# The first batch's gate work moved one attention unit earlier, its normalisation to ScalarE and its gate steps behind the last sum

### What is the reference?

```python
# per batch: x 256x128, context 1601x128, 16 query heads, 4 key/value heads, D = 64
x = x + tanh(g_xattn) * xattn(layernorm(x), ctx)     # rope, relative bias, mask, softmax, Wo
xn = layernorm(x)                                    # the gate work starts here
probs = softmax(xn @ gate_w.T)                       # 8 experts
top_w, top_i = top_k(probs, 2); top_w /= top_w.sum() + 1e-9
h = gelu(xn @ w1 + b1); out_all = h @ w2 + b2        # all 8 experts
x = x + tanh(g_ffn) * (out_all[top_i] * top_w).sum()
```

### What was edited?

The first batch's statistics, turn, gate product and the gate's exponential go from unit 7 to unit 6. The normalisation goes from VectorE to ScalarE, as x * rstd + shift, with shift = -mean * rstd made by three small ScalarE operations. The gate's 21 top-2 steps, of which 10 stood between VectorE's last sums and 11 behind them, all stand behind the last sum now: 8 in front of the last denominator's reciprocal and 13 behind it. In unit 7 the output projection of unit 6 is at step 10 and not 8.

```diff
-GATE_STEPS = {9: (0, 1), 10: (2,)}
-GATE_REST = (3, 4)
...
-CTX_UNIT, FRONT_UNIT = 1, UNITS - 1
+CTX_UNIT, FRONT_UNIT = 1, UNITS - 2
...
-OUT_STEP = (11,) * (UNITS - 1) + (8,)
+OUT_STEP = (11,) * (UNITS - 1) + (10,)
...
 @block.scalar
+            def tokens_normalised():
+
+                act.wait_ge(s["rope_ps"], ROUNDS * PAIRS)
+                act.wait_ge(s["v_ps"], VROUNDS * B)
+                act.wait_ge(s["ln_rstd"], 2)
+                for j in range(QT):
+                    act.activation(shift[:, j:j + 1], mv[:, j, 0:1], ACT.Copy, scale=rstd[:, j:j + 1]).then_inc(s["ln_shift"], 1)
+                act.wait_ge(s["ln_shift"], QT)
+                act.activation(shift[:, 0:QT], shift[:, 0:QT], ACT.Copy, scale=-1.0).then_inc(s["ln_shift"], 1)
+                act.wait_ge(s["ln_shift"], QT + 1)
+                for j in range(QT):
+                    last = act.activation(xn_second[:, j, :], X[:, j, :], ACT.Identity, bias=shift[:, j:j + 1],
+                                          scale=rstd[:, j:j + 1])
+                last.then_inc(s["xn_up"], 1)
...
                     if u == FRONT_UNIT:
                         if t == 1:
                             rstd_of(0, QT, 2)
-                        if t == 4:
+                        if t == 3:
+                            tokens_normalised()
+                        if t == 6:
                             tokens_out(0)
-                        if t == 8:
+                        if t == 9:
                             gate_exp(0)
...
 @block.tensor
-                    if u == FRONT_UNIT and t == 4:
+                    if u == FRONT_UNIT and t == 5:
                         turn_tokens(0)
-                    if u == FRONT_UNIT and t == 6:
+                    if u == FRONT_UNIT and t == 7:
                         gate_logits(0)
...
 @block.vector
                         if t == 0:
                             dve.wait_ge(s["y_up"], HKV)
                             token_variance(0, QT, TT, 2)
-                        if t == 2:
-                            token_norm(0, QT, 2)
-                        if t == 4:
+                        if t == 6:
                             turned_low(0, M, 2)
-                        if t == 7:
+                        if t == 9:
                             gate_start(0)
+                    if u == UNITS - 1:
                         if t in DVE_SUMS[1:]:
                             last_sums(t)
-                        if t in GATE_STEPS:
-                            for part in GATE_STEPS[t]:
-                                gate_weights(0, part)
             last_u = UNITS - 1
-            for part in GATE_REST:
+            for part in (0, 1):
                 gate_weights(0, part)
             last_denominator()
+            for part in (2, 3, 4):
+                gate_weights(0, part)
```

More of the change, by code:

```diff
@@ L172, in flamingo_block @@
         rstd = sb("rstd", [128, TT])
+        shift = sb("shift", [128, QT])
         gates_in = sb("gates_in", [128, 2])
@@ L239, in flamingo_block @@
             ctx_hi ctx_lo wk_hi wk_lo wq_hi wq_lo wq1_up wq1_lo wv_hi wv_lo
-            ln_stats ln_mv ln_var ln_log ln_rstd xn_up xt_ps xt_hi xt_lo
+            ln_stats ln_mv ln_var ln_log ln_rstd ln_shift xn_up xt_ps xt_hi xt_lo
             rope_ps rope_mul rope_two rope_add k_hi direct_up k_lo q_hi q_lo v_ps v_sb
```

### What does the profiler show before the change?

The page is one execution under the profiler, slowest core; times in us unless marked ns, Lnnn a source line. Parts: engine busy times, 40 slices in busy tenths (PEclk is TensorE's granted clock), DMA queues, the critical chain, the costliest instruction groups (busy, mean ns, idle before and its releaser), DMA issues.

```text
span 409.6 us, 5893 instructions; the slowest of 8 cores (404.5 to 409.6 us)
## 1 busy us (share of the span) xinstructions
PE 378.6 (92%) x2016; PEld 175.0 (43%) x2016; DVE 279.7 (68%) x702; ACT 194.1 (47%) x269; POOL 279.0 (68%) x142
## 2 busy tenths in 40 slices
PE   0568879999999999999999999999999979999997
PEld 0343433432344334443442333233233213589996
DVE  6788778877695969377958786774874817743422
ACT  4263333345533543464426344533644566877541
POOL 9165157987999898768778987998799896220000
PEclk9988589999999999999999999999999989999999
DMA  6857910525400360304005405404101010000000
GB/s 149 238 188 156 279 49 2 156 79 119 154 2 1 80 195 0 80 0 155 0 1 137 140 17 164 154 3 159 46 2 48 4 52 2 2 0 2 14 2 13
DMA packets 13525, 31.17 MB, mean 76 GB/s; under 512 B 2052, under 2 KB 3342, under 8 KB 13496
## 3 DMA queue, kind: packets, MB, share of 16 engines
q1 hardware_dynamic: 13496, 30.80, 25.8%
HBM read 22.72 MB, written 0.33 MB: 56 GB/s over the span
## 4 chain that ended last, share of the span: by engine, by line
PE 84%; DVE 7%; DMA 4%; issue 2%; ACT 2%; SPq 1%; POOL 0%; DVEq 0%; ACTq 0%
PE op L835 25%; PE pa L786 12%; PE st L810 11%; PE st L815 10%; PE pa L925 7%; PE mp L736 3%; DMA arena<-in_rope_k 3%; PE mp L737 2%; PE mp L738 2%; PE mp L851 2%; PE mp L862 2%; PE st L736 2%; PE st L737 1%; PE st L738 1%; PE st L786 1%
## 5 line engine op out<-in xcount | busy, mean ns | idle before, releaser
L467 POOL TENSOR_TENSOR esum<-esum,E 128x1024 f32<-128x1024 f32 (+1 forms) x83 | 195.4, 2354 | 22.0 <-ACT E L595 14.2
L595 ACT ACTIVATE E<-st 128x1024 f32<-128x1024 f32 (+1 forms) x104 | 106.2, 1022 | 156.9 <-PE st L815 80.9
L835 PE MATMUL op<-E,V 128*64 128x512 f32 (+1 forms) x416 | 112.5, 624 | 0.0
L1102 DVE TENSOR_REDUCE pm<-pa 128x1 f32<-128x481 f32 x112 | 68.4, 651 | 10.0 <-PE pa L786 8.6
L810 PE MATMUL st<-Q,K 66*128 66x512 f16 (+1 forms) x208 | 73.7, 383 | 1.5 <-DMA Q<-mT 0.8
L786 PE MATMUL pa<-K,Q 65*128 65x320 f16 x224 | 73.5, 337 | 1.1 <-DVE pm L1099 0.5
L815 PE MATMUL st<-Q,K 128*128 128x512 f16 (+1 forms) x208 | 67.7, 382 | 0.0
L1099 DVE CUSTOM_DVE_ANT_0 junk<-pa,WB 128x320 f32<-128x320 f32 x112 | 50.8, 488 | 22.2 <-PE pa L786 20.8
L1124 DVE SCALAR_TENSOR_TENSOR st<-WB,anyb,st 128x512 f32<-128x512 f32 (+1 forms) x48 | 48.0, 1017 | 15.5 <-PE st L810 14.6
L786 PEld LDWEIGHTS pa<-K,Q 65*128 65x128 f16 x224 | 21.1, 96 | 66.2 <-DVE pm L1099 34.9
L835 PEld LDWEIGHTS op<-E,V 128*64 128x64 f32 (+1 forms) x416 | 21.4, 136 | 34.4 <-issue 29.4
(11 more groups left out here) (160 smaller groups left out, 481.7 us busy)
## 6 DMA issues: line engine op xcount, KB each, us to landing
WB<-bias_rel SPq DMA_DIRECT2D x8, 1536.0 KB, 7.3
K<-arena SPq DMA_DIRECT2D x23, 200.1 KB, 3.6
Q<-arena SPq DMA_DIRECT2D x23, 128.0 KB, 2.3
stage<-in_w SPq DMA_DIRECT2D x4, 512.0 KB, 3.7
arena<-in_w SPq DMA_DIRECT2D x4, 512.0 KB, 5.4
arena<-in_ctxT SPq DMA_DIRECT2D x2, 512.0 KB, 9.5
arena<-in_rope_k SPq DMA_DIRECT2D x2, 512.0 KB, 12.2
stage<-in_wq SPq DMA_DIRECT2D x2, 512.0 KB, 11.1
```

The costliest lines, as they stand in the source:

```text
L467: pool.tensor_tensor(acc[0:r], acc[0:r], E[0:r, n % ERING, :], ALU.add).then_inc(s["sum_up"], 1)
L595: act.activation(E[0:r, n % ERING, :], stp[n % 2][0:r, :], ACT.Exp).then_inc(s["e_up"], 1)
L835: last = pe.matmul(op[hf * D:hf * D + D, :], V[0:r, b, t, g * D:(g + 1) * D], E[0:r, n % ERING, hf * 512:hf * 512 + 512], start=(t == 0), ...
L1102: dve.tensor_reduce(pm[:, hq, c:c + 1], src, AX.X, ALU.max).then_inc(s["pa_max"], 1)
```

### What were the times without the change?

| what | value |
|---|---|
| time, median of 3 | 411.1 us (410.88 to 411.11) |
| the profiled execution's own time | 411.39 us |
| its span (slowest core, core 0) | 409.6 us |
| TensorE busy | 378.6 us, 92% |
| VectorE, ScalarE, GpSimd busy | 279.7, 194.1, 279.0 us |
| TensorE's share of the chain that ended last | 84% |
| mean granted TensorE clock from 329.2 to 337.7 us (four stretches beside it: 1.00) | 0.80 |

### What happened to the run time?

Run time went down by 0.63%.

| | median | ratio to the kernel before | 95% interval |
|---|---|---|---|
| kernel before | 411.3 us (8 runs) | | |
| changed kernel | 408.98 us (8 runs) | 0.9937 | 0.9910 to 0.9964 |

The kernel became 0.6% faster, about 2.3 to 2.6 us. The profiled execution took 409.19 us, its span is 407.4 us on core 6.

The account below looks back on a forecast made before the run. TensorE was taken to bound the last two attention units. The terms -4.05 + 0.7 + 1.1 + 0.2 gave -2.05 us, with hidden moved work -2.3: 408.8 us predicted, between 406.7 and 411.2.

Parts of the forecast that it names:

- The last unit gets 4.05 us shorter: Last unit: TensorE's 2.55 us idle before the turn and 1.5 us of half clock both go, 4.05 us saved.
- The statistics, moved in front of a bias: Unit before the last: 0.95 us of statistics land ahead of a bias TensorE waits on; 0.7 us counted lost.
- The turn waits 1.1 us in its new place: Unit before the last: ScalarE's normalisation, 1.1 us, pushes the denominator's logarithm, so the turn waits about 1.1 us.
- VectorE's wait for the turned tokens: Unit before the last: VectorE waiting for the turned tokens may cost 0.2 us.
- some tenths of the moved work hide: A few tenths of a us of the moved TensorE work hide in waits for VectorE, taking -2.05 to -2.3 us.
- The late gate steps cost nothing: Behind the last sum: gate steps delay the first accumulation some 3 us, TensorE has two banks' work; nothing counted.
- the prediction's way to a slower kernel: Clock drop in the unit before (1.5), GpSimd's sums (1), late gates (0.7): 412.0 us; chance of slower 0.09.
- GpSimd's backlog is off the path: Last two attention units: GpSimd is full, but its backlog, about one unit's last sums, is not on the path.
- the main term: Last unit: removing the 2.55 us idle and 1.5 us of half clock saves 4.05 us.

### Why the time came out as predicted, and which terms missed

The main cause of the gain is the normalisation leaving VectorE. In the kernel before its two operations took 3.26 us in the last unit, held up by GpSimd, in front of a bias, with the exponentials and the denominator's logarithm queued behind; TensorE idled 2.55 us before it could turn the tokens, and the granted clock fell behind that idle. With this one step moved to ScalarE, and all else left as before, the kernel took 408.45 us, ratio 0.9923 (0.9901 to 0.9944), against 0.9937 (0.9910 to 0.9964) for the whole change.

The earlier place alone also removes that idle, but at a price. With the whole change in place and only the normalisation back on VectorE, in the unit before, the ratio was 0.9965 (0.9935 to 0.9995): the last unit took 30.76 us, as short as in the changed kernel, and the unit before 36.49 and not 35.13.

Below, stretches are TensorE's, between fixed instructions. The unit before runs from unit 4's output projection to unit 5's, the last unit from there to the first up product of the experts, and the expert jobs' stretch from there to the turn of the second batch's tokens.

- **The last unit gets 4.05 us shorter (2.55 of idle, 1.5 of half clock), and 1.0 of TensorE's work leaves it: right.** It went from 35.64 to 30.67 us on core 0, 4.97 less. Core 7, whose clock didn't fall in the kernel before, took 34.00 us there, so the half clock cost core 0 1.64. With 2.55 of idle and 0.91 of moved products (0.37 and 0.54 in the changed kernel's chain of waits) that makes 5.10; the 0.13 that it is too much stays open. With the turn and products left in the last unit and only the normalisation on ScalarE, the idle was 0.96 us, the clock stayed at 1.00 and the unit took 32.41 us.
- **The statistics, moved in front of a bias, cost 0.7 us in the unit before: right in kind, somewhat too large.** From unit 4's output projection to unit 5's denominator, the stretch in which they stand, TensorE took 14.35 us before and 14.82 after, 0.47 more.
- **The turn waits 1.1 us in its new place: this step failed.** The prediction had TensorE at the turn at 297.1 us, as the logarithm ends. That is the end of step 4; the turn is at the end of step 5, whose product with V ends at 299.98 in the kernel before. There were 2.9 us of room, and ScalarE's normalisation, 1.61 us long, fitted in: the logarithm was done 0.96 us before TensorE came to the turn, and the changed kernel shows no wait there. The length was also counted short, at 1.1: the two passes over the tokens took 0.44 us each, where the prediction put them under 0.37. The row of the kernel before:

```profile
298.97 1.01 PE op L835 x4
```

  It stood in the trace; the steps had been counted one short.

- **VectorE's wait for the turned tokens costs 0.2 us, and some tenths of the moved work hide: right in sum.** From unit 5's denominator to its output projection TensorE took 19.57 us before and 20.32 after: 0.75 for 0.91 of added products. Together the unit before took 1.21 us more where the prediction's terms make 2.7 with the moved products (0.7 + 1.1 + 0.2 + 1.0 - 0.3).
- **The late gate steps cost nothing: this step failed too.** Thirteen of the gate's top-2 steps now stand between VectorE's last reciprocal and its first accumulation. I put the delay at some 3 us, looked at the first accumulation, and found TensorE with two banks' work in hand; a hold of the second batch's tokens stood only in the prediction's way to a slower kernel, at 0.7. But the residual stands behind that accumulation, and the bank it empties is the one in which the gate's weights are turned. The thirteen steps took 4.3 us, two of them 0.92 and 1.08 where the kind takes 0.17 with GpSimd idle, and TensorE waited 0.94 us for the bank; the expert jobs up to the second batch's turn took 18.03 us and not 16.79, 1.24 more. Putting the steps back isn't the cure: that kernel had a ratio of 0.9984 (0.9961 to 1.0006), 1.4 us worse on TensorE, since steps among VectorE's last sums hold these up and the last denominator's product waits 1.9 us.
- **GpSimd's backlog is off the path: right, but only because the change also moves an output projection from step 8 of the last unit to step 10,** which the prediction passed over. With the projection back at step 8 TensorE waited 0.86 us for GpSimd's normalisation of the attention output, and the last unit grew by 1.09 us.

So the sum of -2.3 us met a measured -2.5 (core 0, TensorE from unit 4's output projection to its last product, 126.44 to 123.91 us) because two misses cancelled: 1.1 us for a wait that didn't come, with 0.4 too much for the statistics and the moved work, against 1.24 us for a wait that wasn't counted. The forecast of the main term was sound; the rest of the agreement was luck.

What is left of the change without its main cause is worth little. Beside the kernel with only the normalisation on ScalarE (123.42 us over the same way, core 0), the whole change (123.91) has 1.22 us more in the unit before, 1.74 less in the last unit and 1.02 more in the expert jobs: 0.5 us worse by the traces, and not told apart by the times, whose intervals overlap.

### What carries over to other kernels?

Look at what an engine is doing when a short operation takes many times its usual time: the same pair of operations took 3.26, 1.90 or 0.60 us depending on GpSimd, and moving it to ScalarE, alone, gave as much as the whole change. When an operation moves to another step of a software pipeline, find in the trace the row behind which the waiting engine will come to it; being one step off was 2.8 us here. A shared PSUM bank passes a delay on: ask not only who reads the late result, but what stands behind it on its engine, and which bank that empties.

### What did the runs show of the hardware?

- **VectorE's operations on two SBUF inputs, and the normalisation, were held until a GpSimd operation ended.** A 128x16 product of two SBUF tensors took 0.17 us as a rule; in the kernel with the gate steps back one took 2.28 us, from 345.15 to 347.43, and GpSimd's addition ran from 345.04 to 347.39. The 128x16 reduction behind it, with one input, took 0.17 us from 347.46, while GpSimd's next operation ran from 347.35 to 348.51. In the kernel before the normalisation's first half took 0.95 us and ended at 326.30, the second ended at 328.61; GpSimd's operations beside them ended at 326.22 and 328.53, core 0:

```profile
325.35 0.95 DVE L1163 TENSOR_SCALAR arena<-X,mv,rstd 128x128 f32<-128x128 f32 x1 [0.61 <-ACT rstd L548]
325.06 1.16 POOL L498 TENSOR_TENSOR arena<-stage,arena 128x512 f16<-128x512 f32 x1 [0.90 <-ACT arena L640]
...
326.18 2.35 POOL L467 TENSOR_TENSOR esum<-esum,E 128x1024 f32<-128x1024 f32 x1
```

  In the changed kernel's expert jobs, with GpSimd idle at that moment, the second batch's pair of normalisations took 0.60 us, core 6:

```profile
362.55 0.60 DVE L1179 TENSOR_SCALAR arena<-X,mv,rstd 128x128 f32<-128x128 f32 x2
```

  GpSimd is held as well: its weight part took 1.15 us alone and 2.14 where it began 0.22 us behind a sum of VectorE's, in the changed kernel. The Trainium skill, "SBUF — State Buffer", section "SBUF: two separate sides", says that VectorE and GpSimd share one pair of ports as "an **exclusive lock**, not a bandwidth split", which a VectorE operation needs in a two-port mode or with two SBUF inputs; the traces agree, with the numbers above.

- **The same idle cost a different amount of clock on each core.** All eight cores of the kernel before idled 2.55 or 2.56 us before the turn. On core 7 the granted clock stayed at 1.00 and the unit took 34.00 us; on core 0 one step ran at half clock (35.64 us); on cores 3 and 5 nearly two did (36.98 and 37.11). Why they differ, no run here shows. Windows of cores 5 and 7 over the same stretch:

```profile
326.00:338.00 12.00, 9.44 (x32) 2.86 (x30) 1.86 (x6) 7.22 (x11) 8.97 (x5) 0.72 0.15 45
...
326.00:338.00 12.00, 9.45 (x48) 3.78 (x46) 4.06 (x8) 8.99 (x13) 11.42 (x6) 1.00 0.15 45
```

  Within that stretch the step's four products with V took 1.98 us on core 5 and 1.08 on core 7: the granted clock of that step was half of full on the one and full on the other, 1.2 and 2.4 GHz. The Trainium skill, "TensorE: Matmul & The Clock Gate", section "What's actually happening", names the same two levels. Idles of 0.47, 0.86, 0.94, 0.96 and 1.92 us in these kernels had no lower granted clock behind them. So the removal of the long idle also took away a spread of 3.1 us between cores (124.80 to 127.91), which is 0.02 in the changed kernel.
